# A two-layer decoder: value rows, the output copy and the z products at other steps

## What was changed

The value rows of a batch, on TensorE and on VectorE alike, are made at other steps for every batch but the first: 15, 18 and 19 in layer 0 and 10, 13 and 14 in layer 1, counted as 2, 3 and 4 were. TensorE's wait for their last part moves from the scores to the first value products. ScalarE's copy of the attention output `cT` stands ahead of the step's exponential. In the state-space stage `pX` (entries 0 to 3 are the convolution's inputs, 4 to 7 the z products) gives all four z products to unit 8, ahead of that unit's sum, and the first two convolution inputs to unit 9.

```diff
 AT = {
     "K": (0, 1),
-    "V": (2, 3, 4),
     "Kc": (0, 1),
-    "Vc": (2, 3, 4),
+    "V0": (2, 3, 4),
+    "V": ((15, 18, 19), (10, 13, 14)),
...
-    "pX": (10, 10, 11, 11, 8, 8, 9, 9),
+    "pX": (9, 9, 11, 11, 8, 8, 8, 8),
...
+        def values_at(g, layer):
+
+            for kc in range(KC):
+                for b in pre(g, AT["V0"][kc]):
+                    if b == 0:
+                        yield b, kc
+                for b in pre(g, AT["V"][layer][kc]):
+                    if b > 0:
+                        yield b, kc
...
         def pe_scores(pe, a, n):
-                for name in ("K1", "V2", "Q0", "Q1"):
+                for name in ("K1", "Q0", "Q1"):
                     a.wait_read(pe, b, name)
...
         def pe_values(pe, a, n):
             if qd == 0:
+                a.wait_read(pe, b, "V2")
                 wait(pe, a.cT_ready, b)
...
         def pe_attn / dve_attn:
-                for kc in range(KC):
-                    for b in pre(g, AT["V"][kc]):
-                        pe_v(pe, a, b, b % 2, kc)
+                for b, kc in values_at(g, a.layer):
+                    pe_v(pe, a, b, b % 2, kc)
...
         def act_attn(act, a, steps=STEPS):
             for g in steps:
                 n, i = divmod(g, QUAD)
+                for b in fin(g, AT["C"]):
+                    act.wait_ge(a.av_full, (b + 1) * QUADS)
+                    nc.scalar.activation(cT[:, b % 2], ps[:, 4, 0:4 * S], ACT.Copy).then_inc(a.cT_ready, 1)
                 if has_head(g):
                     act_exp(act, a, g)
...
                         act_k(act, a, b, b % 2, c)
-                for b in fin(g, AT["C"]):
-                    act.wait_ge(a.av_full, (b + 1) * QUADS)
-                    nc.scalar.activation(cT[:, b % 2], ps[:, 4, 0:4 * S], ACT.Copy).then_inc(a.cT_ready, 1)
```

More of the change, by code:

```diff
@@ L369, in order @@
                             yield b, f"K{c}"
-                    for kc in range(KC):
-                        for b in pre(g, AT["V"][kc]):
-                            yield b, f"V{kc}"
+                    for b, kc in values_at(g, self.layer):
+                        yield b, f"V{kc}"
                     if L0:
@@ L1018, in dve_attn @@
                         dve_mask(dve, a, b, b % 2)
-                for kc in range(KC):
-                    for b in pre(g, AT["Vc"][kc]):
-                        dve_v(dve, a, b, b % 2, kc)
+                for b, kc in values_at(g, a.layer):
+                    dve_v(dve, a, b, b % 2, kc)
                 if a.layer == 0:
```

## The computation

```python
# cross attention, 16 heads of 16, context of 361 rows (layer 1 adds a mask)
qh, kh, vh = split(x @ Wq + bq), split(ctx @ Wk + bk), split(ctx @ Wv + bv)
scores = einsum('bhqd,bhkd->bhqk', qh, kh) / 4
attn = softmax(scores)
y = merge(einsum('bhqk,bhkd->bhqd', attn, vh)) @ Wo + bo

# state space, for each of 4 blocks (512 channels, 16 states)
xi, z = split(rms(x) @ W_in.T)
xc = silu(conv4(xi) + conv_b)
delta, Bm, Cm = split(xc @ W_x.T)
delta = softplus(delta @ W_dt.T + b_dt)
hs = scan(exp(delta * A), delta * xc * Bm)     # along time
y = sum_n(hs * Cm) + D * xc
x = x + (y * silu(z)) @ W_out.T
```

## The kernel as it stood

| what | value |
|---|---|
| time, median of 3 runs | 1505.81 us (1505.13 to 1505.91) |
| the profiled execution's own time | 1501.88 us |
| its span | 1500.2 us |
| mean granted TensorE clock | 0.907 |
| PE busy | 1174.3 us, 78% |
| VectorE (DVE) busy | 1107.9 us, 74% |
| ScalarE (ACT) busy | 789.9 us, 53% |
| GpSimd (POOL) busy | 857.6 us, 57% |

### One profiled run, no edit

The page is one execution under the profiler, slowest core; times in us unless marked ns, Lnnn a source line. Parts: engine busy times, 40 slices in busy tenths (PEclk is TensorE's granted clock), DMA queues, the critical chain, the costliest instruction groups (busy, mean ns, idle before and its releaser), DMA issues.

```text
span 1500.2 us, 17292 instructions
## 1 busy us (share of the span) xinstructions
PE 1174.3 (78%) x5946; PEld 682.8 (46%) x5946; DVE 1107.9 (74%) x1598; ACT 789.9 (53%) x1749; POOL 857.6 (57%) x745
## 2 busy tenths in 40 slices
PE   6688888877587878878878788888867678887765
PEld 3455555533243544435444344444434444555444
DVE  3667777575889989799897998979993455545548
ACT  1455555565367656575565755757441344444553
POOL 5600000102597988979889798897992233333414
PEclk9899999989699999999999999999989888898975
DMA  6000010001403204032040230402202100000000
GB/s 194 21 11 11 11 63 1 1 1 70 148 1 132 83 1 188 4 123 92 0 177 14 85 130 0 177 15 84 93 0 64 49 15 15 15 15 2 1 1 22
DMA packets 21028, 79.88 MB, mean 53 GB/s; under 512 B 4274, under 2 KB 7418, under 8 KB 19962
## 3 DMA queue, kind: packets, MB, share of 16 engines
q1 hardware_dynamic: 20942, 78.79, 14.8%
HBM read 77.55 MB, written 1.23 MB: 53 GB/s over the span
## 4 chain that ended last, share of the span: by engine, by line
DVE 30%; PE 28%; POOL 24%; ACT 10%; issue 5%; DMA 4%; SPq 0%; DVEq 0%; POOLq 0%; ACTq 0%
PE ps L513 26%; POOL arena L1561 13%; POOL arena L1572 7%; DVE ps L1642 5%; DVE hstat L942 4%; DMA arena<-bc_scratch 3%; DVE arena L1644 3%; DVE arena L1607 3%; ACT arena L730 3%; DVE arena L1646 2%; DVE arena L929 2%; PE ps L577 2%; ACT L508 2%; DVE arena L994 1%; ACT ps L1461 1%
## 5 line engine op out<-in xcount | busy, mean ns | idle before, releaser
L513 PE MATMUL ps<-arena 128*32 128x100 f32 (+11 forms) x3188 | 488.6, 387 | 112.0 <-ACT arena L730 33.3
L1561 POOL TENSOR_TENSOR arena<-arena 128x1600 f32<-128x1600 f32 x128 | 456.5, 3577 | 65.6 <-DVE ps L1642 44.4
L513 PE MATMUL ps<-arena,ident 128*128 128x400 f32 x1024 | 395.8, 536 | 106.2 <-POOL arena L1572 64.4
L513 PEld LDWEIGHTS ps<-arena 128*32 128x32 f32 (+10 forms) x3188 | 247.8, 148 | 305.1 <-issue 113.9
L1461 ACT ACTIVATE ps<-arena 128x400 f32<-128x400 f32 x512 | 282.8, 589 | 179.1 <-DVE arena L1644 137.1
L513 PEld LDWEIGHTS ps<-arena,ident 128*128 128x128 f32 x1024 | 201.4, 202 | 285.7 <-DVE arena L1644 58.4
L1642 DVE TENSOR_TENSOR_SCAN ps<-ps,arena 128x800 f32<-128x800 f32 x160 | 291.4, 1821 | 17.6 <-POOL arena L1561 9.3
L730 ACT ACTIVATE arena<-ps,hstat 100x361 f32<-100x361 f32 x256 | 143.9, 563 | 187.2 <-DVE hstat L942 187.2
L488 POOL TENSOR_SCALAR stat<-stat 100x1 f32<-100x1 f32 (+1 forms) x44 | 8.8, 200 | 338.7 <-DVE stat L469 338.1
L1646 DVE TENSOR_TENSOR_SCAN arena<-ps,arena 128x800 f32<-128x800 f32 x96 | 168.6, 1805 | 39.6 <-ACT ps L1461 37.4
L1572 POOL TENSOR_TENSOR arena<-arena 128x1600 f32<-128x1600 f32 x48 | 171.4, 3572 | 8.5 <-DVE arena L1646 8.5
(11 more groups left out here) (182 smaller groups left out, 1093.8 us busy)
## 6 DMA issues: line engine op xcount, KB each, us to landing
arena<-bc_scratch SPq DMA_DIRECT2D x64, 800.0 KB, 6.6
arena<-in_ctxT SPq DMA_DIRECT2D x16, 361.0 KB, 3.0
arena<-in_w_in SPq DMA_DIRECT2D x4, 1024.0 KB, 8.1
arena<-in_expT SPq DMA_DIRECT2D x1, 2048.0 KB
arena<-in_w_out SPq DMA_DIRECT2D x4, 512.0 KB, 3.4
arena<-in_mask SPq DMA_DIRECT2D x8, 141.0 KB
wo<-in_L_Wo SPq DMA_DIRECT2D x2, 512.0 KB
arena<-in_xT SPq DMA_DIRECT2D x1, 800.0 KB
```

The costliest lines, as they stand in the source:

```text
L513: return nc.tensor.matmul(outp, lhsT, rhs, start=first, stop=last)
L1561: nc.gpsimd.tensor_tensor(bx[:, unit % BX].rearrange("p (j t) -> p j t", j=SEGMENT), bbc[:, nq].rearrange("p (j t) -> p j t", j=SEGMENT), ...
```

## Forecast, written ahead of the run

Waits between engines, none of them full in the attentions, were taken to set the pace at three places; 15 + 24 + 35 = 74 us gained, about 8 us handed back, likeliest 1440 us, range 1412 to 1474 us.

## Timing with the edit

The kernel now needs 5.0% less time.

| what | before | changed |
|---|---|---|
| time, median of 4 runs beside each other | 1505.86 us (1505.13 to 1514.62) | 1429.99 us (1427.94 to 1441.15) |
| ratio, with its 95% interval | | 0.9499 (0.9439 to 0.9559) |
| span of the profiled execution | 1500.2 us | 1427.9 us |
| mean granted TensorE clock | 0.907 | 0.922 |
| start to the first scan | 396.7 us | 389.6 us |

The kernel is 75.9 us faster. The last three rows split the profiled spans at VectorE's first and last scan (the first at 396.7 and 389.6 us, the last at 1134.2 and 1099.0 us): 7.1 us came from the first attention and what is ahead of it, 28.1 us from the state-space rounds, 37.1 us from the part with the second attention.

What follows compares the result with a forecast made beforehand.

Steps and rivals of the forecast that it cites:

- the three places: Batch turns of the first attention, batch turns of the second, and one place in each state-space round set the pace.
- All three terms of the sum: First attention 15 us, second attention 24 us, state-space rounds 35 us; together 74 us.
- the part handed back: About 8 us of the 74 us lost to new waits of GpSimd and VectorE and value products landing in other steps.
- forecast 24 us: Second attention: value rows made where their buffer is free save 4 us at each of six batch turns.
- forecast 15 us: First attention: maxima can follow the scores directly, saving 2.5 us at each of six batch turns.
- the copy as a detail inside its terms: Attentions: copy ahead of the exponential helps TensorE's output product, costs the exponential about 0.5 us; no term of its own.
- forecast 35 us: State-space rounds: z products ahead of the sum give VectorE its 6 us and GpSimd most of its wait back.
- 5 us each: State-space stage: gain taken for each of seven rounds, 35 us together.
- the other side: Slower case: z products delay the state-space sum, moved value products give attentions nothing; about 1522 us, chance of slower 0.04.
- The new waits that were feared: State-space rounds: GpSimd and VectorE, each busy near 88 to 90 in a hundred, meet new waits; within the 8 us.
- The feared hold of TensorE by the two banks: State-space rounds: ScalarE frees two banks late, z products hold TensorE and delay the sum, 2 to 3 us in each of seven.

## Afterwards

### Why the prediction was right, and which of its terms were mis-sized

The time came out at 1429.99 us where 1440 us was forecast, inside 1412 to 1474 us. The direction and the three places were right. All three terms of the sum were mis-sized, in opposite directions, TensorE's clock was in none of them, and the part handed back did not appear; that the total came within 10 us is in part luck.

**The main cause.** 76 us went because waits at three fixed places of the schedule went, and with them some of TensorE's slow stretches. The value rows alone, on the kernel before, gave 38.1 us (1467.6 us), the z and convolution products alone 27.1 us (1478.6 us), the copy alone 11.6 us (1494.2 us); together 76.8. No work was saved: VectorE was busy 1107.9 us before and 1108.2 after. The Trainium skill, "Perfetto Trace Analysis", section "Optimization Strategy", says to find the gaps between slices on the engine that is optimised for, and the semaphore and instruction behind each. Here the gaps worth time were found that way (2.10, 6.67 and 6.01 us on VectorE), but in the attentions VectorE was not the busiest engine: TensorE was (231 of 298 us of the second attention, VectorE 139).

**Second attention, forecast 24 us, measured about 37.** VectorE had stood 6.67 us for value products that TensorE issues two steps later. The forecast took 4 us for each of six turns from one batch to the next, read from the 4.7 us between the value rows and the exponential, and it had no clock in it. That size was too small. Six stretches hold one such turn each, the first from the end of the state-space rounds to the first output row, the others from one output row to the next, and they became 5.1 to 7.7 us shorter (7.4, 6.4, 7.7, 5.4, 5.8, 5.1). The value rows are the cause: with them alone the last five took 28.2, 30.0, 28.2, 27.4 and 27.1 us, nearly as in the changed kernel (28.3, 28.5, 28.8, 27.4, 27.1); with the copy alone 34.5, 36.2, 34.0, 33.4 and 32.6, as before.
Part of it was the clock. In the stretch that gained most (36.2 us before, 28.5 us after) dummy products on the kernel before held TensorE's granted clock at 1.00 with the wait in place, and it took 33.4 us: the wait is 4.9 us, and 2.8 us were the clock, 0.82 there before and 1.00 after. In the last of the six the same reading gives 3.5 us for the wait and 1.6 for the clock. So where the two can be told apart the wait itself was near the 4 us forecast, and the clock made up most of what was missing. In the other stretches the dummy products brought the clock only to 0.95, and their shares stay open. Not every fall counted: dummy products that took away the other fall, at the output product, raised the clock of that stretch from 0.82 to 0.91 and left it at 36.2 us; behind the output product TensorE then still waited 1.59 us for VectorE, which waited 2.06 us for GpSimd's part of a normalisation. The Trainium skill, "TensorE: Matmul & The Clock Gate", section "What's actually happening", says that the array's clock is gated at half rate or full according to how busy it has been. The trace agrees on the two levels: read microsecond by microsecond it shows 0.5 or 1.0 (1.2 and 2.4 GHz), but for those in which the clock changed.

**First attention, forecast 15 us, 7.1 in this pair of traces.** The forecast took 2.5 us for each turn, since the maxima would follow the scores directly. That step failed in part: a normalisation and two scalings stand between them on VectorE, so the exponential came 2.45 us after TensorE began its value products (152.47 to 154.92), against 3.95 before (159.43 to 163.38), 1.5 us earlier. At the same granted clock a stretch between output rows became 1.4 us shorter (37.6 us before and 36.2 with the whole attention part changed, both at 0.95). Of these the value rows alone give 0.9 us (40.7 to 39.8, both at 0.87) and the copy alone 0.5 us (37.6 to 37.1, both at 0.95). The forecast counted the copy as a detail inside its terms; it is a third of this one.
The rest is the clock, and one piece of work that moved. Stretches of the changed kernel took 34.5 us at a clock of 1.00 and 37.7 us at 0.91; the unchanged code took 37.6 us at 0.95 in one trace and 40.7 us at 0.87 in another. And one batch's value rows, 12 matmul records, went from before the first output row to the sixth stretch behind it (265 records for 253): the first output row came at 90.6 us where it had come at 95.1, while the last two stretches grew from 47.4 and 32.4 us to 50.1 and 33.8. Over five traces in which this stage's code is that of before, the first scan starts at 396.7, 400.2, 405.0, 405.4 and 400.9 us, mean 401.6; over two with the changed code at 389.6 and 385.7, mean 387.7. That is 14 us, near the forecast, but by another road: a turn gave 1.4 us at the same clock and not 2.5, and a clock that was up more often gave the rest. In 20 stretches of the unchanged code it never read above 0.95, in 4 of 8 of the changed code 1.00. The agreement with 15 us is luck. And since the clock moves it, the first scan says little about a part alone: it started at 398.8 us with the value rows alone and at 391.5 us with the copy alone, though at the same clock the value rows gave more.

**State-space rounds, forecast 35 us, measured 28 (27 with this part alone).** The chain was as forecast: z products behind a sum, then ScalarE, then a scan waiting 6.01 us, then GpSimd waiting 5.40 us. All 34.5 us of VectorE's wait for ScalarE ahead of that scan in six rounds went. The term "5 us each" was about 1 us a round too large (28.1 us over seven rounds is 4.0): VectorE now waits 1.9 to 2.0 us in each round for the sum that stands behind two convolution products. Putting those behind the sum again changed nothing (1428.75 us): then it waits 2.2 us for the convolution's input instead. So a wait of about 2 us in a round comes in either order of TensorE's products at that place.

**The 8 us handed back, and the other side.** The parts add (76.8 against 75.9 us, each measured with an interval of 5 to 9 us to either side), so no loss from their meeting shows. The new waits that were feared did come, but inside the state-space term. The feared hold of TensorE by the two banks did not happen: TensorE ran the four z products in one piece of 5.54 us, and ScalarE copied the last two together in 0.88 us, without a wait.

### What to carry to other kernels

Where engines follow one list of steps, look for a wait whose releaser stands at a later step of the list, and move the waiting work to the step at which its buffer is really free; price the move by the engine that idles further down, and ask what else stands ahead of the freed work on its own engine. Where TensorE's clock moves between its two levels in a stage, add the slow products that lie on the chain to the price of the wait. Size a gain below 10 us from several traces, not from one pair, and from stretches with the same granted clock.

### What the runs showed of the hardware

- The granted clock of the same code differs between executions. Thirteen runs of the kernel before had a mean clock of 0.894 to 0.908 and took 1497.9 to 1517.7 us; and in the first attention, whose code was the same in both traces, the stretch between the same two output rows took 37.57 us at 0.95 and 40.70 us at 0.87.
- An idle stretch on TensorE of 1.2 us, behind shorter ones, was followed by products at half rate: the 8 score records of step 16 took 1.54 us, and 0.87 us where the idle places were filled. A later batch of the kernel before shows that the length of one idle stretch does not tell: there the same records came behind 2.36 us of idle time and took 0.87 us, and the clock fell only behind them.
- A float32 product of 128x100 appeared as two matmul records and took 0.23 us (20 products, 40 records, 4.60 us), so the mean of one record is half the price of a product.
